# Constants made beside the read of X, operand rows left uncleared, first loads behind the last store

## The diff under test

The distance table, the table of distances to the middle, the slopes, the bias rows and a v_cols with its ones are made once, in the block that reads X, by GpSimd, VectorE and ScalarE; that block also stores the bias rows to DRAM. Layers a and b share them; c has a v_cols of its own, which GpSimd fills beside the split. Operand rows are no longer cleared: the score matmuls read 48 rows of a tile (54 where bias rows are, 49 in c, where the row of ones is now loaded from DRAM). The bound is computed at the end of the projection's block, and the loads of the first four heads are issued there, after the wait for the last store; the attention block issues the loads from the second group on.

```diff
-def project_qkv(..., longest2, damp=None):
+def project_qkv(..., ident, safe, wide, operands, damp=None):
...
             norms(BURSTS - 1)
+            pe.wait_ge(bound_step, 1)
+            pe.matmul(norm2_ps[0:1, 0, 0:P], longest_row[:, :], ident, start=True, stop=True).then_inc(row_done, 1)
...
             longest(BURSTS - 1)
+            link = counter(dve, bound_step)
+            dve.wait_ge(longest_done, BURSTS)
+            link(dve.tensor_reduce(longest_row[:, :], longest2[:, :], AX, ALU.max))
+            dve.wait_ge(row_done, 1)
...
+            dve.tensor_scalar(wide[:, :], top[:, :], safe ** 2, None, ALU.is_gt)
...
             for b in range(RING):
                 sp.wait_ge(stored[b], 16 * 3 * (SPLITS // RING))
+            operands.load(sp, 0, 0)
...
-    def clear(self, pool, shift_rows=False):
-        pool.memset(self.q_rows[:].bitcast(F32), 0.0).then_inc(self.cleared, 1)
-        pool.memset(self.k_rows[:].bitcast(F32), 0.0).then_inc(self.cleared, 1)
-        pool.memset(self.v_cols[:], 0.0).then_inc(self.cleared, 1)
-        pool.wait_ge(self.cleared, 3)
-        if shift_rows:
-            for row in (32, PAIR_ROW + 32):
-                pool.memset(self.k_rows[row:row + 32, :, :, :], 1.0).then_inc(self.cleared, 1)
-            pool.wait_ge(self.cleared, 5)
-        pool.memset(self.v_cols[:, :, :, :, HD:HD + 1], 1.0)
+    def depth(self, tile):
+        if self.shift_dram is not None:
+            return ROWS + 1
+        return ROWS + 6 * (tile == 1 and self.bias_dram is not None)
+    def load(self, sp, hg, b):
...
-def bound_scores(nc, tag, longest2, safe, wide, ident):
...
         def _(sp):
-            with sp.Fori(0, BATCH) as b:
-                for hg in range(HG):
...
+            def ahead(b, hg):
+                sp.wait_ge(o_out, b * (2 * HG) + (2 * hg + 2))
+                operands.load(sp, hg % HG, b + hg // HG)
+            with sp.Fori(0, BATCH - 1) as b:
+                for hg in range(1, HG + 1):
+                    ahead(b, hg)
+            for hg in range(1, HG):
+                ahead(BATCH - 1, hg)
...
-                    rows = slice(PAIR_ROW * tile, PAIR_ROW * (tile + 1))
+                    rows = slice(PAIR_ROW * tile, PAIR_ROW * tile + operands.depth(tile))
...
+class Constants:
...
+    def make(self, dve, ident, ident_ready):
+        link = counter(dve, self.made)
+        for h, s in enumerate(alibi_slopes()):
+            last = dve.memset(self.slopes[:, h:h + 1], -s)
+        link(last)
+        link(dve.memset(self.rows[:, 3, :], 1.0))
+        link(dve.memset(self.v_cols[:], 0.0))
+        link(dve.memset(self.v_cols[:, :, :, :, HD:HD + 1], 1.0))
+        dve.wait_ge(ident_ready, 2)
+        link(dve.tensor_tensor(self.diagonal[:, :], self.slopes[0:HEADS, :], ident[0:HEADS, 0:HEADS], ALU.mult))
+        link(dve.tensor_reduce(self.slope_of[:, :], self.diagonal[:, :], AX, ALU.add))
+        dve.wait_ge(self.counted, 2)
+        link(dve.tensor_copy(self.away[:, :], self.away[:, :].bitcast(I32)))
...
+        link(dve.tensor_tensor(self.rows[:, 2, :], self.rest[:, :], self.rows[:, 1, :], ALU.subtract))
+    def keep(self, sp):
+        sp.wait_ge(self.made, self.steps)
+        sp.dma_start(self.bias_dram[3:6].rearrange("r h t -> h r t"), self.rows[:, 0:3, :]).then_inc(self.kept, 16)
+        for row in (0, 1, 2, 6, 7, 8):
+            sp.dma_start(self.bias_dram[row], self.rows[:, 3, :]).then_inc(self.kept, 16)
+        sp.wait_ge(self.kept, 16 * 7)
...
-            layer_norm(..., beside={"sync": lambda sp: fetch(sp, V), "gpsimd": clear_too, "scalar": scalar})
+            layer_norm(nc, f"{tag}_ln", X, XN, XT, ident, beside={"sync": fetch} | scalar)
...
-        bound_scores(nc, f"{tag}_bound", longest2, safe, wide, ident)
...
         def make_table(act):
-            distances.take(act).then_inc(table_step, 1)
...
             act.activation(table[:, 0, :], table[:, 0, :], ACT.Exp, scale=rate[:, 0:1])
...
# centre_and_split, layer c
+        @block.gpsimd
+        def _(pool):
+            pool.memset(operands.v_cols[:], 0.0).then_inc(v_cleared, 1)
+            pool.wait_ge(v_cleared, 1)
+            pool.memset(operands.v_cols[:, :, :, :, HD:HD + 1], 1.0)
...
             sp.wait_ge(stored, 16 * 7 * BATCH)
+            operands.load(sp, 0, 0)
...
# build, the block that reads X
                 sp.dma_start(X[:, :, :], x_dram).then_inc(read, 16)
+                const.keep(sp)
                 sp.wait_ge(read, 16)
```

More of the change, by code:

```diff
@@ L206, in project_qkv @@
         squares = kk.sb(f"{tag}_squares", [P, 2 * RING, CHUNK])
+        longest2 = kk.sb(f"{tag}_longest2", [P, BURSTS])
+        longest_row = kk.sb(f"{tag}_longest_row", [P, 1])
+        of_head = kk.sb(f"{tag}_of_head", [1, 2, VW])
+        bound = kk.sb(f"{tag}_bound", [1, VW])
+        top = kk.sb(f"{tag}_top", [1, 1])
         qk_ps = kk.ps(f"{tag}_qk_ps", [P, RING, BANK])
@@ L221, in project_qkv @@
         v_out = kk.sem(f"{tag}_v_out")
+        bound_step = kk.sem(f"{tag}_bound_step")
+        row_done = kk.sem(f"{tag}_row_done")
         block = stack.enter_context(nc.Block())
@@ L304, in _ @@
             longest(BURSTS - 1)
+            link = counter(dve, bound_step)
+            dve.wait_ge(longest_done, BURSTS)
+            link(dve.tensor_reduce(longest_row[:, :], longest2[:, :], AX, ALU.max))
+            dve.wait_ge(row_done, 1)
+            groups = norm2_ps[0:1, 0, 0:P].rearrange("o (a w h) -> o w h a", a=2, w=2)
+            link(dve.tensor_reduce(of_head[:, :, :], groups, AX, ALU.max))
+            link(dve.tensor_tensor(bound[:, :], of_head[:, 0, :], of_head[:, 1, :], ALU.mult))
+            link(dve.tensor_reduce(top[:, :], bound[:, :], AX, ALU.max))
+            dve.tensor_scalar(wide[:, :], top[:, :], safe ** 2, None, ALU.is_gt)
         @block.scalar
@@ L343, in _, with __init__ @@
                 sp.wait_ge(stored[b], 16 * 3 * (SPLITS // RING))
+            operands.load(sp, 0, 0)
 PAIR_ROW = 64
 class Operands:
-    def __init__(self, tag, k):
+    def __init__(self, tag, k, v_cols, parts_dram, keys, far=0, bias_dram=None, shift_dram=None, ones_dram=None):
         self.q_rows = k.sb(f"{tag}_q_rows", [P, 2, GH, SEQ], BF16)
         self.k_rows = k.sb(f"{tag}_k_rows", [P, 2, GH, SEQ], BF16)
-        self.v_cols = k.sb(f"{tag}_v_cols", [P, 2, TPB, GH, VW])
-        self.cleared = k.sem(f"{tag}_cleared")
@@ L359, in clear @@
[L359 to L368 removed]
+        self.v_cols = v_cols
@@ new lines, in __init__ @@
+        self.parts_dram, self.keys, self.far = parts_dram, keys, far
+        self.bias_dram, self.shift_dram, self.ones_dram = bias_dram, shift_dram, ones_dram
+        self.loaded = [k.sem(f"{tag}_loaded{half}") for half in range(2)]
+        extra = (bias_dram is not None) * 2 + (shift_dram is not None) * 4
+        self.all_in = 16 * (4 * len(SLOT_RUNS) + extra)
+    def depth(self, tile):
+        if self.shift_dram is not None:
+            return ROWS + 1
+        return ROWS + 6 * (tile == 1 and self.bias_dram is not None)
@@ new lines, in load @@
+    def load(self, sp, hg, b):
+        half, hs, at = hg % 2, slice(hg * GH, (hg + 1) * GH), bass.ds(b * SEQ, SEQ)
+        loaded, side = self.loaded[half], SEQ // 2
+        for tile in range(2):
+            q_from = self.parts_dram[self.far * tile, 0, hs].rearrange("h r t -> r h t")
+            k_from = self.parts_dram[self.far * tile, self.keys, hs].rearrange("h r t -> r h t")
+            cols, q_at = slice(0, SEQ), at
+            if self.shift_dram is not None:
+                cols, q_at = slice(tile * side, (tile + 1) * side), bass.ds(b * SEQ + tile * side, side)
+            for n, count in SLOT_RUNS:
+                row = PAIR_ROW * tile + n * HD
+                rows = slice(row, row + count * HD)
+                q_run, k_run = (slice(at_ * HD, (at_ + count) * HD) for at_ in (Q_SLOTS[n], K_SLOTS[n]))
+                sp.dma_start(self.k_rows[rows, half, :, :], k_from[k_run, :, at]).then_inc(loaded, 16)
+                sp.dma_start(self.q_rows[rows, half, :, cols], q_from[q_run, :, q_at]).then_inc(loaded, 16)
+            if self.shift_dram is not None:
+                row = PAIR_ROW * tile + ROWS
+                sp.dma_start(self.q_rows[row:row + 1, half, :, cols],
+                             self.shift_dram.unsqueeze(0)[:, hs, q_at]).then_inc(loaded, 16)
+                sp.dma_start(self.k_rows[row:row + 1, half, :, :],
+                             self.ones_dram.unsqueeze(0)[:, hs, :]).then_inc(loaded, 16)
+        if self.bias_dram is not None:
+            rows = slice(PAIR_ROW + ROWS, PAIR_ROW + ROWS + 6)
+            sp.dma_start(self.q_rows[rows, half, :, :], self.bias_dram[0:6, hs, :]).then_inc(loaded, 16)
+            sp.dma_start(self.k_rows[rows, half, :, :], self.bias_dram[3:9, hs, :]).then_inc(loaded, 16)
@@ L457, in _ @@
         def _(sp):
+            sp.wait_ge(operands.loaded[0], operands.all_in)
             with sp.Fori(0, HEADS // GH) as hg:
@@ L679, in attend_transposed @@
```

(98 more changed lines are left out.)

107 lines of the change are left out of this document (21 added, 86 removed).

## The computation

```python
# a: attention with a linear distance bias (ALiBi)
scores = einsum('bqhd,bkhd->bhqk', q, k) / sqrt(head_dim)
bias = -abs(pos[None, :] - pos[:, None])
probs = softmax(scores + slopes[None, :, None, None] * bias[None, None])
out = einsum('bhqk,bkhd->bqhd', probs, v).reshape(B, L, D) @ Wout + bout
# b: attention with a distance decay
scores = einsum('bhsd,bhtd->bhst', q, k) / sqrt(D)
scores = scores * exp(-abs(distance_decay[0]) * dist)
out = einsum('bhst,bhtd->bhsd', softmax(scores), v)   # then out_w, out_b
# c: correlation of centred tokens, no weights
corr = softmax(einsum('bthd,bThd->bhtT', x_centered, x_centered))
out = einsum('bhtT,bThd->bthd', corr, xh)
# the chain
x = x + attn_a(layernorm(x)); x = x + moe(layernorm(x)); x = x + attn_b(layernorm(x)); x = x + moe(layernorm(x))
x = x + fast_weights(layernorm(x)); x = x + lora(layernorm(x)); x = x + attn_c(layernorm(x)); x = x + lora(layernorm(x))
```

## The kernel as it stood

| what | value |
|---|---|
| median of 3 runs | 3620.84 us (3614.31 to 3624.82) |
| profiled execution, its time | 3614.17 us |
| profiled execution, span of the core | 3611.5 us |
| PE busy | 2940.0 us (81%) |
| DVE busy | 2250.9 us (62%) |
| ACT busy | 2358.0 us (65%) |
| POOL busy | 462.7 us (13%) |

### Profiler output for the unedited kernel

The page is one execution under the profiler, slowest core; times in us unless marked ns, Lnnn a source line. Parts: engine busy times, 40 slices in busy tenths (PEclk is TensorE's granted clock), DMA queues, the critical chain, the costliest instruction groups (busy, mean ns, idle before and its releaser), DMA issues. The chain is left out here.

```text
span 3611.5 us, 55084 instructions
## 1 busy us (share of the span) xinstructions
PE 2940.0 (81%) x18300; PEld 1335.7 (37%) x18300; DVE 2250.9 (62%) x3797; ACT 2358.0 (65%) x3466; POOL 462.7 (13%) x320
## 2 busy tenths in 40 slices
PE   4588888799997458888879999967878743999997
PEld 2122222566665211111156666622236541111115
DVE  6477777677777746666767777667789865000004
ACT  5589888455443658989945544464633345999993
POOL 5000000000001300000000000035635331000002
PEclk9799999899998779999989999989989966999998
DMA  3444431000000443334200000000000003222210
GB/s 92 66 57 57 56 54 24 24 0 0 0 0 5 118 76 50 44 49 53 36 24 0 0 1 0 0 25 1 0 0 0 0 2 98 40 40 40 40 27 26
DMA packets 78673, 110.84 MB, mean 31 GB/s; under 512 B 11777, under 2 KB 42497, under 8 KB 77649
## 3 DMA queue, kind: packets, MB, share of 16 engines
q1 hardware_dynamic: 78480, 108.32, 18.0%
HBM read 80.59 MB, written 27.69 MB: 30 GB/s over the span
## 5 line engine op out<-in xcount | busy, mean ns | idle before, releaser
L809 ACT ACTIVATE b_direct_probs<-b_direct_s_ps 128x1024 f32<-128x1024 f32 x512 | 473.6, 1095 | 63.2 <-DVE b_direct_s_ps L833 58.6
L1447 ACT ACTIVATE m_mix_hidden<-m_mix_up_ps 128x512 f32<-128x512 f32 x512 | 305.7, 597 | 293.9 <-PE m_mix_up_ps L1391 293.7
L809 ACT ACTIVATE a_direct_probs<-a_direct_s_ps 128x1024 f32<-128x1024 f32 (+10 forms) x512 | 430.1, 940 | 86.4 <-DVE a_direct_s_ps L836 82.7
L809 ACT ACTIVATE c_att_probs<-c_att_s_ps 128x1024 f32<-128x1024 f32 x512 | 470.2, 1166 | 15.9 <-PE c_att_s_ps L746 13.7
L1399 PE MATMUL m_mix_down_ps<-m_w,m_mix_hidden 128*128 128x128 f32 x4096 | 474.8, 276 | 0.0
L1399 PEld LDWEIGHTS m_mix_down_ps<-m_w,m_mix_hidden 128*128 128x128 f32 x4096 | 467.2, 192 | 15.3 <-issue 15.3
L1391 PE MATMUL m_mix_up_ps<-m_mix_ZT,m_w 128*128 128x512 f32 x1024 | 470.4, 617 | 0.0
L833 DVE TENSOR_TENSOR b_direct_s_ps<-b_direct_s_ps,b_distance 128x512 f32<-128x512 f32 x512 | 333.0, 695 | 171.8 <-PE b_direct_s_ps L746 171.8
L836 DVE SCALAR_TENSOR_TENSOR a_direct_s_ps<-a_distance,a_slopes,a_direct_s_ps 128x512 f32<-128x512 f32 (+3 forms) x512 | 352.8, 732 | 140.0 <-PE a_direct_s_ps L746 138.1
L822 DVE COPY c_out_t<-c_att_o_ps 128x512 f32 x32 | 20.6, 686 | 477.0 <-PE c_att_o_ps L765 477.0
L765 PE MATMUL b_direct_o_ps<-b_direct_probs,b_v_cols 128*32 128x512 f32 x2048 | 279.5, 624 | 3.8 <-ACT b_direct_probs L809 3.8
(11 more groups left out here) (343 smaller groups left out, 3623.7 us busy)
## 6 DMA issues: line engine op xcount, KB each, us to landing
qk_parts<-b_qkv_parts SPq DMA_DIRECT2D x96, 128.0 KB, 2.4
qk_parts<-a_qkv_parts SPq DMA_DIRECT2D x48, 128.0 KB, 2.4
a_k_rows<-qk_parts SPq DMA_DIRECT2D x32, 192.0 KB
a_q_rows<-qk_parts SPq DMA_DIRECT2D x32, 192.0 KB
b_k_rows<-qk_parts SPq DMA_DIRECT2D x32, 192.0 KB
b_q_rows<-qk_parts SPq DMA_DIRECT2D x32, 192.0 KB
qk_parts<-c_split_parts SPq DMA_DIRECT2D x24, 256.0 KB, 3.6
c_k_rows<-qk_parts SPq DMA_DIRECT2D x32, 192.0 KB
```

The costliest lines, as they stand in the source:

```text
L809: act.activation(probs[:, J % 2, j, lo:hi], s_ps[:, slot(hg, n), lo:hi], ACT.Exp).then_inc(exped, 1)
L1447: act.activation(hidden[:, f, :], up_ps[:, f % UP_BANKS, :], ACT.Silu).then_inc(silu_done, 1)
```

## On the chip

Change in run time: -1.2%.

The changed kernel takes 3578.11 us in the median of 4 runs (3567.29 to 3581.67) against 3620.11 us before, 42.0 us less: the ratio is 0.988, its 95% interval 0.9853 to 0.9906.

A forecast was written before the change was run, and what follows sets the result against it. GpSimd, ScalarE, the stores and block boundaries were taken to set the order at the three layers' heads. 15 + 11 + 10 + 6.8 + 6.5 + 0.5 - 4.5 = 45 us saved, giving about 3575 us, range 3562 to 3591.

The forecast's parts named there:

- Norms: Norms of a, b and c: 15, 11 and 11.5 us shorter, once GpSimd and the distance pass leave the path.
- v_cols, the operand that holds v, cleared by GpSimd beside c's split: Layer c's split: clearing v_cols there gives back about 1.5 us of the 11.5 us gained in c's norm.
- Loads behind the last store: Before the first scores: loads issued directly behind the stores gain 6.8 us in a, 6.5 in b, about 0.5 in c.
- The opening block, which now also makes the constants: Kernel's start, over at 11.6 us before: waiting also for the bias rows adds an estimated 4.5 us.
- Score matmuls over 48 to 54 rows instead of 64 should keep their time.: Attention of the three layers: no change in score matmul time, as their columns do not change.
- a lower clock only as the way to a slower end: Three attention stages: lower granted clock loses over 100 us, at about 3680 us; slower end given 0.03.
- the gain at the heads of the layers: Heads of a, b and c: shorter norms and earlier loads, 45 us in all after the opening block's 4.5 us.

## Looking back

### Why the prediction was right in its time, and where a step of it failed

The prediction said 3575 us; 3578.11 were measured, 42.0 us below the kernel before. The main cause is that the heads of the three attention layers (the norm, and the way from there to the first scores) became shorter: in the profiled executions the norms of a, b and c by 15.5, 11.8 and 11.7 us, and the way from the projection's or split's first matmul to the first scores by 17.4 us in all, against 4.2 us more in the opening block. Those 52.2 us are partly lost again, 15.7 us of them in the attention of a and b; this execution, the slowest of four, gained 31.6 us.

Two parts of the change carry the gain: the constants made once, and the loads right behind the stores. With the clears put back and 64 rows read, so that mainly these two are left, the kernel took 3573.14 us against 3616.06, 43 us less. Leaving out the clears and reading 48 rows bought nothing more between them: against that kernel the profiles show the norms 15 us shorter and the attention of a and b 18 us longer, at a lower clock.

- **Norms.** Predicted were 15, 11 and 11.5 us, from VectorE's scalings that stood still beside GpSimd and ScalarE's pass over the distances; 15.5, 11.8 and 11.7 us came. That VectorE stands still beside GpSimd is shown: with the clears alone put back, a step of 0.17 us again lasts until the clear that it meets ends, and c's norm takes 38.2 instead of 27.1 us; with the same clears and the VectorE steps written with two inputs, it takes 27.2. What the prediction did not separate is which of GpSimd's work counted: in c it was the clears (11.1 us), in a and b the constants made there and the clears that came late behind them, for the clears alone cost only 2.0 and 1.6 us. The constants' share follows by subtraction; they were not put back by themselves.
- **v_cols, the operand that holds v, cleared by GpSimd beside c's split: predicted to cost 1.5 us.** The step that met the clear took 0.87 instead of 0.75 us; hardly anything was lost.
- **Loads behind the last store.** Predicted 6.8, 6.5 and 0.5 us. With the bound's block and the late loads put back the kernel took 3589.09 us, 11 us more (14 by the ratios), and in the profiles 6.7 us more in a and 6.1 in b. The traces before and after show 8.4 and 9.4 us there; 1.7 and 3.3 us of these are not explained by this part. c gained nothing; its first scores now wait last for the added load of ones, but that this took the gain was not tried.
- **The opening block, which now also makes the constants.** Predicted were 4.5 us more; 4.2 were measured.
- **The step that failed: "Score matmuls over 48 to 54 rows instead of 64 should keep their time."** The prediction left them out of its sum, and named a lower clock only as the way to a slower end, at over 100 us. Reading fewer rows did lower the granted clock and cost time, though far less. In the kernel before, this one edit made 3623.27 us out of 3616.41; in the changed kernel with clears that hold nothing up it is the difference between 3570.27 us with 64 rows and 3583.33 with 48; with clears that do, between 3573.14 and 3599.25. In the profiles 10 to 17 us of that lie in the attention of a and b, at a mean clock in a of 0.94 to 0.95 with 64 rows and 0.91 to 0.93 with 48. The traces show how: between two groups of four attention heads TensorE waits about 2 us for ScalarE, and there the clock fell to 1.2 GHz 19 to 24 times in a and b with 48 rows and 11 to 15 times with 64, and stayed there 124 to 141 us instead of 92 to 94. In c TensorE has no such waits; its clock is 0.99 and its attention 471 to 472 us with either number of rows. So the prediction had two wrong terms, the gain at the heads of the layers 7 us too small and the rows not counted, and that they cancelled to within 3 us was luck.

What stays open: by what the rows act on the clock, since the same waits in the same order end in a fall more often with 48 rows; and why the pairs differ by 7 to 26 us. Part of the latter is the tail after c, which was 92.5 or 92.4 us in two profiles and 84.6 to 86.6 in the others, without any order by the edits. There too it is the clock: in these two TensorE spent 53.5 us of the tail at 1.2 GHz, in the other six 36 to 37. With 64 rows read, writing VectorE's steps so that the clears hold nothing up made the norms 14.4 us shorter but the kernel only 3 us faster (3570.27 against 3573.14 us), so the norms' gain is shown in the profiles, and only with 48 rows also in the time (3583.33 against 3599.25).

By the Trainium skill (TensorE: Matmul & The Clock Gate, Part 1) the clock has two levels and follows how busy the engine has been. The traces agree on the levels: of two windows around the same wait of 2.34 us in a's attention one has a clock of 0.50, the other 1.00 of 2.4 GHz, and the means between 0.91 and 0.97 are mixtures of the two. Why the number of rows matters, no run here shows.

### What to carry to other kernels

When a short VectorE step lasts many times its usual time, compare its end with the end of what GpSimd was doing: moving GpSimd's work to a stretch where VectorE waits anyway, or writing the step with two inputs from SBUF if GpSimd only writes, gives the time back. What counts is which steps the GpSimd work meets, not its length: 9 us of clears cost 2 us where they met the first means and 21 us cost 11 us where they reached into the scalings. And a matmul that reads fewer rows is not free of consequences where TensorE has to wait now and then: compare the granted clock over the whole stage before and after, look at how often it falls behind a wait, and keep the edit apart from the others when timing.

### What the runs showed of the hardware that was not expected

- With the same matmuls, columns and order, reading 48 to 54 instead of 64 rows of the two operands lowered the mean granted clock of layer a's attention, a stretch of 500 us, by 0.02 to 0.03 in three pairs, and TensorE's busy time there rose by 7 to 12 us. In layer c, where TensorE has no wait of over 1.5 us, 49 instead of 64 rows left the clock at 0.99.
- A VectorE step beside several GpSimd clears in a row sometimes gets its turn after each (2.10, 3.42 and 1.71 us in a with the clears put back) and sometimes after none (10.03 us in b before, through three clears). What decides it was not tried.
- After the change the attention's block of a begins 13.6 us after the last load was issued (87.84 to 101.42 us), where it began 4.5 us after the bound before (97.23 to 101.69); in b it is 12.6 us. It costs little here, as the loads land only then too. The trace has transfers of instructions that land until 99.57 us in a, 1.9 us before the block begins (before: until 100.18, 1.5 us ahead), so the block's code seems to come in between the loads; no run tried it.
